# An LSTM of 256 steps on one core: forget gate first, new c by a scan, one set of gate banks, one loop of four-step groups

## What was changed

- The matmuls of a step are in the order f, (i, g) for half 0, then half 1, then o; f has a semaphore of its own. ScalarE takes Sigmoid of f, then one Sigmoid of i and g together, then of o; VectorE multiplies f by c as soon as f is there.
- The new c is one scan over groups of three elements (state = state * by + add): the three give 0 * state + 2 * sigmoid(2g), hence that minus 1 times i, and plus f*c. g's weights are doubled, so that 2 * sigmoid - 1 is tanh. c lies in SBUF.
- There is one set of five gate banks. The seed of step t+1 comes in ScalarE's queue between the two tanh of c of step t.
- The projection is made for 4 steps at a time from the resident Wx, in matmuls of 32 output rows: three, three and two of its eight pieces behind steps 1, 2 and 3; x and h are turned behind step 0. One loop of 64 groups replaces the two nested ones. x, y and the output go in windows of four steps.

```diff
+            def step(tick, s):
+                now = tick + TICK * (s + 1)
+                pe.wait_ge(h_ready[0], now)
+                pe.wait_ge(gates_seeded, now)
+                for q in (F, I, G):
+                    recur(0, q, 0)
+                recur(0, F, 1)
+                pe.wait_ge(h_ready[1], now)
+                recur(1, F, 0).then_inc(f_done[0], 1)
+                recur(1, I, 0)
+                recur(1, G, 0).then_inc(ig_done[0], 1)
+                recur(1, F, 1).then_inc(f_done[1], 1)
+                recur(0, I, 1)
+                recur(0, G, 1)
+                recur(1, I, 1)
+                recur(1, G, 1).then_inc(ig_done[1], 1)
                 for c in range(NC):
                     for to in range(NC):
-                        last = recur(s, c, 2, O, to, to)
+                        last = recur(c, O, to)
                 last.then_inc(o_done, 1)
...
+            with pe.Fori(0, 16 * NW, 16) as tick:
+                for s in range(BODY):
+                    step(tick, s)
+                    if s == 0:
+                        pe.wait_ge(hist_ready, tick + 16)
+                        pe.wait_ge(x_rows_loaded, tick + 16)
+                        turn_h()
+                        turn_x()
+                    if s == 1:
+                        pe.wait_ge(xT_ready, tick + 16)
+                    for m in ((), (0, 1, 2), (3, 4, 5), (6, 7))[s]:
+                        last = project(m, proj_ps, xT)
+                    if s == BODY - 1:
+                        last.then_inc(proj_done, 1)
...
                 for c in range(NC):
-                    act.wait_ge(ifg_done[c], t + 1)
-                    nc.scalar.activation(gates[:, t % 2, c, 0:3 * N].rearrange("p (g n) -> p g n", n=N), preact(t, c, 3),
-                                         ACT.Tanh, scale=0.25).then_inc(tanh_done[c], 1)
+                    act.wait_ge(f_done[c], t + 1)
+                    nc.scalar.activation(f_gate[:, c:c + 1, :], preact(t, 2 * c, 1), ACT.Sigmoid).then_inc(f_ready[c], 1)
+                    act.wait_ge(ig_done[c], t + 1)
+                    nc.scalar.activation(i_and_g(c), preact(t, 2 * c + 1, 2), ACT.Sigmoid).then_inc(ig_ready[c], 1)
                 act.wait_ge(o_done, t + 1)
-                nc.scalar.activation(tanh_o[:, :, :], preact(t, 2, NC), ACT.Tanh, scale=0.25)
+                nc.scalar.activation(o_gate[:, :, :], preact(t, 4, NC), ACT.Sigmoid)
                 for c in range(NC):
                     act.wait_ge(c_ready[c], t + 1)
-                    nc.scalar.activation(tanh_c[:, c, :], c_ps(t, c), ACT.Tanh, scale=0.5).then_inc(tanh_c_done[c], 1)
+                    nc.scalar.activation(tanh_c[:, c, :], c_of(c), ACT.Tanh).then_inc(tanh_c_done[c], 1)
+
+                    if c == 0:
+                        seed(t + 1)
...
+                def keep(c):
+                    dve.wait_ge(f_ready[c], t + 1)
+                    nc.vector.tensor_tensor(scan_add(c)[:, 2, :], f_gate[:, c, :], c_of(c), ALU.mult
+                                            ).then_inc(fc_ready[c], 1)
 
                 def new_c(c):
+                    dve.wait_ge(fc_ready[c], t + 1)
+                    dve.wait_ge(ig_ready[c], t + 1)
+                    nc.vector.tensor_tensor_scan(states[:, c, :], scan[:, c, 0, :], scan[:, c, 1, :], 0.0, ALU.mult, ALU.add
+                                                 ).then_inc(c_ready[c], 1)
 
                 def hidden(c):
                     dve.wait_ge(tanh_c_done[c], t + 1)
+                    nc.vector.tensor_tensor(h[:, c, t % BODY, :], o_gate[:, c, :], tanh_c[:, c, :], ALU.mult
+                                            ).then_inc(h_ready[c], TICK)
 
+                keep(0)
                 new_c(0)
+                keep(1)
                 new_c(1)
                 hidden(0)
                 hidden(1)
```

More of the change, by code:

```diff
@@ L19, in lstm_residual_kernel, with window_rows @@
     I, F, O, G = range(4)
-    BLOCK = P // N
-    NBLK = T // BLOCK
     BODY = 4
-    TURNS = BLOCK // BODY
+    NW = T // BODY
     W = BODY * N
[L27 to L39, removed]
+    TICK = 16 // BODY
+    RING = 4
+    PLACES = 10
+    STEP = PLACES * N
+    assert D == HID and NC == 2 and T % (BODY * RING) == 0
+    PLACE = {(F, 0): 0, (I, 0): 2, (G, 0): 3, (F, 1): 4, (I, 1): 6, (G, 1): 7, (O, 0): 8, (O, 1): 9}
+    PIECES = list(PLACE)
     x_steps = x.rearrange("n t d -> t n d")
     out_steps = out.rearrange("n t d -> t n d")
+    def window_rows(steps, w, c):
+        return steps[BODY * w:BODY * (w + 1), :, P * c:P * (c + 1)]
     with ExitStack() as ctx:
@@ L55, in lstm_residual_kernel @@
         wh = sb("wh", [P, NC, 4 * HID])
-        wx_piece = [sb(f"wx_piece{s}", [P, P]) for s in range(BODY)]
         b_in = sb("b_in", [NM, P])
-        bias = sb("bias", [P, NM])
+        bias = sb("bias", [P, PLACES])
         ident = sb("ident", [P, P])
         cond_in = sb("cond_in", [N, HID])
[L61 to L70, removed]
-        h = sb("h", [P, NC, BODY, N])
[L72 to L75, removed]
+        x_first = sb("x_first", [2 * W, D])
+        x_rows = sb("x_rows", [W, D])
@@ L76, in lstm_residual_kernel @@
+        xT_first = sb("xT_first", [P, NC, 2 * W])
+        xT = sb("xT", [P, NC, W])
+        xproj = [sb(f"xproj{i}", [P, BODY, STEP]) for i in range(2)]
+        y = sb("y", [NC * W, RING, P])
+        h = sb("h", [P, NC, BODY, N])
+        hist = sb("hist", [P, NC, W])
+        f_gate = sb("f_gate", [P, NC, N])
+        o_gate = sb("o_gate", [P, NC, N])
+        scan = sb("scan", [P, NC, 2, 3 * N])
+        states = sb("states", [P, NC, 3 * N])
         tanh_c = sb("tanh_c", [P, NC, N])
-        gates_ps = ctx.enter_context(nc.psum_tensor("gates_ps", [P, 2, 3, 512], F32))
+        gates_ps = ctx.enter_context(nc.psum_tensor("gates_ps", [P, PLACES // 2, 512], F32))
@@ new lines, in scan_by, with scan_add, i_and_g, c_of @@
+        def scan_by(c):
+            return scan[:, c, 0, :].rearrange("p (n e) -> p e n", e=3)
+        def scan_add(c):
+            return scan[:, c, 1, :].rearrange("p (n e) -> p e n", e=3)
+        def i_and_g(c):
+            flat = scan[:, c, :, :].rearrange("p k e -> p (k e)")
+            return flat[:, 2:2 + 2 * (3 * N - 2)].rearrange("p (g e) -> p g e", g=2)[:, :, 0:3 * N - 2:3]
+        def c_of(c):
+            return states[:, c, :].rearrange("p (n e) -> p e n", e=3)[:, 2, :]
+        def turned_x():
+            return turn_ps[:, 0:NC * W]
@@ L99, in lstm_residual_kernel @@
         x_rows_loaded = sem("x_rows_loaded")
-        y_loaded = sem("y_loaded")
-        piece_loaded = [sem(f"piece_loaded{s}") for s in range(BODY)]
-        y_stored = sem("y_stored")
+        y_loaded = [sem(f"y_loaded{r}") for r in range(RING)]
+        y_stored = [sem(f"y_stored{r}") for r in range(RING)]
         ident_set = sem("ident_set")
+        banks_written = sem("banks_written")
         zeros_set = sem("zeros_set")
+        x_first_turned = sem("x_first_turned")
+        inputs_turned = sem("inputs_turned")
+        xT_first_ready = sem("xT_first_ready")
         bias_set = sem("bias_set")
+        wx_scaled = sem("wx_scaled")
         wh_scaled = sem("wh_scaled")
@@ L139, in _, with load_rows, load_y @@
-            sp.dma_start(x_first[:, :], x_steps[0:BLOCK]).then_inc(x_first_loaded, 16)
-            sp.dma_start(x_lead[:, :], x_steps[BLOCK:FIRST]).then_inc(x_first_loaded, 16)
+            def load_rows(w):
+                w = min(w, NW - 1)
+                sp.dma_start(x_rows[:, :], x_steps[BODY * w:BODY * (w + 1)]).then_inc(x_rows_loaded, 16)
+            def load_y(w):
+                r, turn = w % RING, w // RING
+                if turn:
+                    sp.wait_ge(y_stored[r], 16 * NC * turn)
+                for c in range(NC):
+                    sp.dma_start(y[W * c:W * (c + 1), r, :], window_rows(x_steps, w, c)).then_inc(y_loaded[r], 16)
@@ L141, in _, with store @@
+            def store(w):
+                sp.wait_ge(y_ready, w + 1)
+                for c in range(NC):
+                    sp.dma_start(window_rows(out_steps, w, c), y[W * c:W * (c + 1), w % RING, :]
+                                 ).then_inc(y_stored[w % RING], 16)
+            sp.dma_start(x_first[:, :], x_steps[0:2 * BODY]).then_inc(x_first_loaded, 16)
+            sp.dma_start(b_in[:, :], b.rearrange("(m p) -> m p", p=P)).then_inc(b_loaded, 16)
             sp.dma_start(cond_in[:, :], cond[:, :]).then_inc(cond_loaded, 16)
-            sp.dma_start(b_in[:, :], b.rearrange("(m p) -> m p", p=P)).then_inc(b_loaded, 16)
@@ L143, in _ @@
             sp.dma_start(wh[:, 1, :], Wh[P:2 * P, :]).then_inc(wh_loaded, 16)
[L144 to L172, removed]
+            load_rows(2)
+            load_y(0)
+            for i in range(NW):
+                sp.wait_ge(x_turned, i + 1)
+                if i + 1 < NW:
+                    load_rows(i + 3)
+                if i > 1:
+                    store(i - 2)
+                if i + 1 < NW:
```

(185 more changed lines are left out.)

131 lines of the change are left out of this document (45 added, 86 removed).

## The program it belongs to

```python
xW = jnp.einsum('ntd,dk->ntk', x, Wx) + b        # x: 8 x 256 x 256
c0 = jnp.zeros_like(h0)                          # h0 = cond: 8 x 256
def step(carry, xw_t):
    prev_h, prev_c = carry
    a = xw_t + prev_h @ Wh                       # Wh: 256 x 1024
    i = jax.nn.sigmoid(a[:, :H])
    f = jax.nn.sigmoid(a[:, H:2 * H])
    o = jax.nn.sigmoid(a[:, 2 * H:3 * H])
    g = jnp.tanh(a[:, 3 * H:])
    next_c = f * prev_c + i * g
    next_h = o * jnp.tanh(next_c)
    return ((next_h, next_c), next_h)
...
return x + hs                                    # all float32
```

## The kernel as it stood

| what | value |
|---|---|
| median of 3 runs | 546.12 us (546.03 to 547.73) |
| the profiled execution | 548.15 us, its span 546.2 us |
| TensorE matmuls (PE) / weight loads (PEld) busy | 476.9 us (87%) / 416.6 us (76%) |
| VectorE (DVE) / ScalarE (ACT) busy | 312.9 us (57%) / 255.2 us (47%) |
| mean granted TensorE clock | 0.983 |
| chain that ended last, by engine | PE 56%, DVE 25%, issue 10%, ACT 7% |
| tanh of c, one (L220) | 175 ns, 512 of them |
| DMA | 25.76 MB, 47 GB/s |

### One profiled run, no edit

How to read it: one execution, slowest core, us unless ns; L and a number is a source line. 1 busy time by engine, 2 the same in 40 slices (tenths; PEclk the granted TensorE clock), 3 DMA queues, 4 the chain that set the end, 5 groups by cost and what they waited for, 6 DMA issues and landing times.

```text
span 546.2 us, 72152 instructions
## 1 busy us (share of the span) xinstructions
PE 476.9 (87%) x33419; PEld 416.6 (76%) x33419; DVE 312.9 (57%) x2239; ACT 255.2 (47%) x1600; POOL 0.7 (0%) x6
## 2 busy tenths in 40 slices
PE   8688888988888888888898888888988898889886
PEld 7577777777777777777777777777777777777775
DVE  1455556556565565656556565565556555655655
ACT  0145444444544454444544454455454544444443
POOL 0000000000000000000000000000000000000000
PEclk8779999999999999999999999999999999999999
DMA  8311111111111111111111111111111111111110
GB/s 257 105 35 34 41 39 44 44 35 39 43 44 43 29 53 34 43 40 43 44 33 53 31 44 44 41 43 34 46 41 39 43 35 48 34 43 43 38 43 22
DMA packets 44673, 25.76 MB, mean 47 GB/s; under 512 B 4972, under 2 KB 44124, under 8 KB 44636
## 3 DMA queue, kind: packets, MB, share of 16 engines
q1 hardware_dynamic: 44204, 23.85, 15.5%
q10 hardware_dynamic: 432, 1.57, 0.8%
HBM read 23.31 MB, written 2.10 MB: 47 GB/s over the span
## 4 chain that ended last, share of the span: by engine, by line
PE 56%; DVE 25%; issue 10%; ACT 7%; DMA 1%; SPq 0%; DVEq 0%
PE gates_ps L340 46%; DVE gates_ps L246 9%; DVE products L253 8%; PE proj_ps L371 7%; ACT gates L214 6%; DVE h L266 5%; DVE gates L246 2%; DMA b_in<-in_L_cond_b_dram 1%; PE turn_ps L328 1%; PE turn_ps L333 1%; DVE xproj L231 0%; ACT tanh_c L220 0%; PE gates_ps L403 0%; ACT tanh_o L217 0%; PE gates_ps L377 0%
## 5 line engine op out<-in xcount | busy, mean ns | idle before, releaser
L340 PEld LDWEIGHTS gates_ps<-h,wh 128*32 128x32 f32 x32768 | 320.9, 109 | 93.6 <-issue 79.5
L340 PE MATMUL gates_ps<-h,wh 128*32 128x32 f32 x32768 | 342.9, 199 | 50.7 <-DVE h L266 40.5
L253 DVE SCALAR_TENSOR_TENSOR products<-gates 128x16 f32<-128x16 f32 x512 | 89.2, 174 | 199.6 <-ACT gates L214 199.3
L214 ACT ACTIVATE gates<-gates_ps 128x24 f32<-128x24 f32 x512 | 97.6, 191 | 208.4 <-PE gates_ps L340 184.7
L371 PE MATMUL proj_ps<-xT,wx_piece 128*128 128x128 f32 x512 | 125.6, 328 | 10.4 <-issue 10.3
L220 ACT ACTIVATE tanh_c<-gates_ps 128x8 f32<-128x8 f32 x512 | 88.9, 175 | 23.2
L371 PEld LDWEIGHTS proj_ps<-xT,wx_piece 128*128 128x128 f32 x512 | 76.9, 189 | 26.4 <-issue 17.2
L246 DVE SCALAR_TENSOR_TENSOR gates_ps<-products 128x8 f32<-128x8 f32 x512 | 89.4, 175 | 8.8
L266 DVE SCALAR_TENSOR_TENSOR h<-tanh_o,tanh_c 128x8 f32<-128x8 f32 x512 | 85.4, 167 | 8.8 <-ACT tanh_c L220 0.7
L246 DVE SCALAR_TENSOR_TENSOR gates<-products 128x8 f32<-128x8 f32 x512 | 81.2, 159 | 0.0
L217 ACT ACTIVATE tanh_o<-gates_ps 128x16 f32<-128x16 f32 x256 | 46.9, 183 | 28.2 <-PE gates_ps L340 3.5
(11 more groups left out here) (41 smaller groups left out, 27.3 us busy)
## 6 DMA issues: line engine op xcount, KB each, us to landing
wx_piece<-in_L_cond_Wx_dram SPq DMA_DIRECT2D x256, 64.0 KB, 1.9
y<-in_x_dram SPq DMA_DIRECT2D x15, 128.0 KB
out_dram<-y SPq DMA_DIRECT2D x15, 128.0 KB
x_rows<-in_x_dram SPq DMA_DIRECT2D x14, 128.0 KB
wx<-in_L_cond_Wx_dram ACTq DMA_DIRECT2D x2, 512.0 KB, 4.6
wh<-in_L_cond_Wh_dram ACTq DMA_DIRECT2D x1, 512.0 KB, 6.7
wh<-in_L_cond_Wh_dram SPq DMA_DIRECT2D x1, 512.0 KB, 6.9
x_rows<-in_x_dram SPq DMA_DIRECT2D x3, 112.0 KB
```

The costliest lines, as they stand in the source:

```text
L214: nc.scalar.activation(gates[:, t % 2, c, 0:3 * N].rearrange("p (g n) -> p g n", n=N), preact(t, c, 3), ACT.Tanh, scale=0.25).then_inc(tan ...
L253: nc.vector.scalar_tensor_tensor(out=products[:, c, :], in0=g[:, 0:2 * N], scalar=1.0, in1=g[:, 2 * N:4 * N], op0=ALU.add, op1=ALU.mult).t ...
L340: last = nc.tensor.matmul(gates_ps[U * j:U * (j + 1), s % 2, part, W * third:W * (third + 1)], wh[:, c, col:col + U], h[:, c, :, :].rearra ...
```

## A guess before measuring

The prediction took a 1.97 us ring per step, closed by tied paths through c and o, to bound the kernel. 546 - 8.5 (block ends 6.5, first projection 2) + 4 (tanh from SBUF) gave 541 us, range 530 to 553.

## Measured

Slower: a run takes 11.5% more time than it did.

The kernel after takes 609.43 us (607.85 to 610.74, 4 runs) where the kernel before takes 546.5 us beside it: a ratio of 1.1146, interval 1.111 to 1.1183. The change costs 63 us; 541 us had been forecast. The granted clock is 0.983 in both profiles.

A forecast was written before the change was run, and what follows sets the result against it.

The forecast's parts named there:

- The ring: One turn of the step loop, 1.97 us, from h of half 0 starting TensorE's matmuls to the next step's matmuls.
- an earlier c gains nothing: Step loop: only the path through c gets shorter; c would wait for o, so the step stays near 1.97 us.
- A step stays near 1.97 us: Step loop: the path of 64 matmuls with o last, o's activation, tanh of c and h stays, near 1.97 us.
- The sum: Whole kernel: 546 - 8.5 + 4 gives 541 us.
- the block's end: End of each of 16 blocks: turning x and h in step 0's gap saves some 0.4 us each, about 6.5 us.
- the first projection: Projection ahead of the steps: made shorter, it may give 2 us.
- the path through o: Step's matmuls with o last, o's activation, tanh of c, h: loses 4 us over 256 steps by the SBUF read.
- The tanh of c from SBUF: ScalarE in each step: reading SBUF instead of PSUM costs some 15 ns more, 4 us over 256 steps.
- TensorE's wait for the seed behind h's: Start of each step: TensorE looks at the seed's semaphore after h's, perhaps one hundredth of a us lost each step.
- The seed between the two tanh of c holds TensorE back: ScalarE's queue: if it adds 0.05 us a step, 13 us more, 554 us; chance of slower overall 0.26.
- two paths tie: Step loop: sum for new c ends at 302.80, tanh of o starts at 302.79; both paths close the ring.

## Review

### Why the prediction was wrong

The main cause of the loss is the way x and the output are moved, not the gates. The change replaced big transfers by five small ones in each group of four steps, each folding steps and batch into 32 rows. Each stops TensorE's stream of weight loads for some 0.13 to 0.18 us, about 0.9 us after its issue; of the five stops four delay a step's gates and one falls in the pause between two steps. So two of a group's four steps take 2.47 and 2.42 us, and the other two, here called clean, 2.05. With these transfers alone replaced by ones of one step's rows, and GpSimd copying the projection's input, the kernel took 562.24 us and not 609.43: 47 of the 63 us. The same kind of transfer put once into each step of the old loop made that 42 us slower. Four more in a group of the new loop cost 40 us, four plain ones of as many bytes 3 us.

Point by point:

- *The ring is bound through o, and an earlier c gains nothing.* Right. After the change the scan ended at 305.64 and the tanh of c started at 305.89, 0.08 us behind o's activation. With the tanh moved ahead of o in ScalarE's queue, and h waiting for both, the kernel took 588.68 us, 21 us less. With the three costs below undone an ordinary step takes 1.96 us, with c as early as in the change: 0.01 us less than before it.
- *A step stays near 1.97 us.* Wrong, and this is the step that failed: a clean step takes 2.05 us, and two of four take over 2.4 us. The sum had terms for the block's end, the first projection and the path through o, and none for the transfers, though the small ones are in the change and not in the old loop; they cost 47 us. The old kernel moved 47 GB/s, the new one 15 GB/s; the amount moved said nothing. In the old loop x and the output went by one load and one store per 16 steps, and the two steps with them took some 0.1 us longer. The 0.08 us by which a clean step grew lies in the ring. By the medians of both traces VectorE's wait for the tanh grew by 0.07 us, the tanh by 0.03 and the time to o's activation by 0.03 (why is open), and TensorE starts 0.06 us sooner.
- *The tanh of c from SBUF costs 15 ns a step, 4 us.* Right in kind, too small: 206 against 172 ns, 34 ns. With half 0's scan in PSUM the kernel took 603.16 us, 6.3 us less.
- *TensorE's wait for the seed behind h's costs a hundredth of a us.* Wrong in sign. (The sum didn't hold it either: 0.01 us in 256 steps is 2.6 us, and only the 4 us of the tanh were added.) The seed's wait became the instruction ahead and h's the one in the weight load, which starts 0.05 us after h ends where it was 0.12 us.
- *Nothing was said of VectorE's wait for the tanh.* Counts that rise by 4 made it an instruction of its own, and h began 0.10 us after the tanh, where it had been 0.03 us. With all counts rising by one the kernel took 594.43 us, 15 us less.
- *The seed between the two tanh of c holds TensorE back*, the way to the other side that was named, was not what happened: in a clean step the seed ended at 306.22 us and h of half 0 at 306.37 us.
- *What the ends of blocks give back, 6.5 us, and the shorter first projection, 2 us.* The first holds by the traces. Before, the step at a block's end took 2.42 us and the others 1.97; after, the step that turns x and h takes 2.05 us like the other clean ones. 0.45 us at 15 ends is some 7 us. The second can't be told: step 0 starts at 19.07 us where it was 18.41, and in other runs with the new beginning unchanged it starts at 17.0 to 19.1 us.

The three costs, 47, 15 and 6 us by the single edits, add up to 68 us, more than the loss of 63. With all three undone (other transfers, counts of one, half 0's scan in PSUM) and the change's gates, scan, banks and loop kept, the kernel took 537.55 us, 9 us under the kernel before (10 us under it as measured beside it, 547.64). So without these costs the change is worth about 9 us, and the way it waits, keeps c and moves data cost 72. Most of the 9 us is not the gates': the ends of blocks give some 7 us and an ordinary step, 1.96 us for 1.97, some 3. What f ahead of i and g brings alone was not tried.

### What to carry to other kernels

Price every transfer that a change puts into a loop, by its pattern and not by its bytes: an issue of 0.61 to 0.65 us for 32 rows stood for a stop of TensorE, one of 0.27 to 0.31 us did not, nor a plain one of 0.43 us, and a stretch of weight loads with few records at full clock shows where. When two paths tie, find which instruction in the queue holds the shorter one back before shortening it: moving the tanh of c ahead of o was worth 21 us, and with the transfers and the counts mended it gave 529.02 us. Look after a change at how each wait is carried, in its instruction or ahead of it: 0.07 us in a ring of 256 steps came to 15 us.

### What the runs showed of the hardware

A transfer between DRAM and SBUF whose steps and batch lie in 32 rows stopped TensorE's weight loads for some 0.13 to 0.18 us, about 0.5 us before its data moved (300.42 and 300.89 us for one load of x_rows), for loads and stores alike. Transfers of 8 rows times 8 windows, with the same two dimensions on both sides, and of 32 neighbouring rows of Wx left no such gaps. Which property of the pattern it is, and what it holds up inside TensorE, stays open; copies within SBUF left gaps too, of some 0.15 and 0.07 us in a group. A bulk load on 8 partitions at a time moved about 60 GB/s and held up every transfer queued behind it, for 17.2 us of TensorE's time. TensorE had stopped at 80.5 us of that trace and worked again from 97.5; the granted clock was at 0.50, the lower of its two levels (1.2 GHz), from 82.4 to 102.9 us.
